# Third layer of a four-layer recurrent network: where the second half's row scatters and the third group's output norm stand in program order

## The diff under test

First, each of the second half's 16 scatters of rows waits for one more opened expert tile (its first matmuls are done): the first for one, the last for sixteen. Before, all 32 scatters went out without such a wait. Second, on VectorE the residual of group 1 and the output norm of group 2 stand between attention steps 13 and 14, and no longer behind step 16.

```diff
-ATT_ROUTE, ATT_EXPERTS, ATT_HALVES = 3, 8, 10
+
+ATT_ROUTE, ATT_EXPERTS, ATT_HALVES, ATT_LAST = 3, 8, 10, 14
@@ VectorE
             combine_out(0)
             combine_out(1)
-            steps(*range(ATT_HALVES, NT + 1))
+            steps(*range(ATT_HALVES, ATT_LAST))
+            add_residual(1)
             combine_out(2)
+            steps(*range(ATT_LAST, NT + 1))
             add_residual(0)
-            add_residual(1)
             combine_out(3)
             add_residual(2)
             add_residual(3)
@@ GpSimd
             def scatter_x(k):
                 for c in range(2):
                     for t in range(HALF_TILES * k, HALF_TILES * (k + 1)):
+                        if k == 1:
+
+                            pool.wait_ge(opened, 1 + HALF_TILES * c + t - HALF_TILES)
                         pool.indirect_dma_start(
                             out=K.x_slots[k], out_offset=bass.IndirectOffsetOnAxis(ap=K.place_i[:, c, t:t + 1], axis=0),
                             in_=K.xn[:, t, :], in_offset=None).then_inc(x_scattered[k], 16)
```

## The computation

```python
xn = _layernorm(x)
s = L2_attention(xn)            # causal, one head, 2048 x 2048
g = silu(L2_ffn(xn))
x = x + s * g

def per_group(xf, lw, lb):                                # four groups
    combine, dispatch = top2_dispatch(xf, Wg, C)
    h = moe_apply(xf, combine, dispatch, W1, b1)          # 24 experts, 128 -> 512
    h = relu(layer_norm(h, lw, lb))
    return moe_apply(h, combine, dispatch, W2, b2)        # 512 -> 128
out = ...                                                 # the groups' outputs, in the order of the tokens
return layer_norm(out + x, ln_out_w, ln_out_b)
```

## Baseline

| | |
|---|---|
| time, median of 3 | 2011.4 us (2007.44 to 2013.03) |
| profiled execution: time, span | 2016.86 us, 2015.1 us |
| busy share of the span: PE, DVE, ACT, POOL | 86%, 72%, 57%, 14% |
| third layer's scatters of rows (L1923) | 1130.5 to 1169.8 us of the span |
| last residual work of the third layer ends | 1403.2 us |

### Profiler output for the unedited kernel

The page is one execution under the profiler, slowest core; times in us unless marked ns, Lnnn a source line. Parts: engine busy times, 40 slices in busy tenths (PEclk is TensorE's granted clock), DMA queues, the critical chain, the costliest instruction groups (busy, mean ns, idle before and its releaser), DMA issues. The chain is left out here.

```text
span 2015.1 us, 45662 instructions
## 1 busy us (share of the span) xinstructions
PE 1723.3 (86%) x18649; PEld 844.0 (42%) x18649; DVE 1455.9 (72%) x2543; ACT 1144.1 (57%) x2249; POOL 288.2 (14%) x404
## 2 busy tenths in 40 slices
PE   4699999999999982789997798693779999999957
PEld 2222222232222322434444454682325555655546
DVE  5889999999999923664555607646778888889625
ACT  3278888888888890332222254352317766777734
POOL 1000000000000000000000435532012222111123
PEclk8799999999999996899998799896659999999978
DMA  4112111211111002100001469851411111111032
GB/s 135 36 53 63 53 49 63 70 61 50 49 57 41 11 3 68 59 1 0 0 0 36 173 208 336 242 177 56 164 37 34 30 32 36 32 31 31 13 80 80
DMA packets 67936, 138.45 MB, mean 69 GB/s; under 512 B 16736, under 2 KB 34032, under 8 KB 63920
## 3 DMA queue, kind: packets, MB, share of 16 engines
q1 hardware_dynamic: 52728, 105.21, 16.6%
q0 software_dynamic: 14704, 29.47, 4.8%
q10 hardware_dynamic: 296, 0.85, 0.1%
HBM read 86.38 MB, written 48.71 MB: 67 GB/s over the span
## 5 line engine op out<-in xcount | busy, mean ns | idle before, releaser
L758 ACT ACTIVATE heads_probs<-heads_pS 128x512 f32<-128x512 f32 (+3 forms) x1664 | 854.4, 571 | 220.5 <-PE heads_pS L635 211.8
L781 DVE TENSOR_REDUCE heads_run_max<-heads_pM 128x1 f32<-128x1024 f32 x512 | 598.5, 1217 | 50.3 <-PE heads_pM L659 48.2
L635 PE MATMUL heads_pS<-heads_qs,heads_ks 75*32 75x512 bf16 (+3 forms) x6656 | 615.3, 371 | 12.1 <-ACT heads_probs L758 8.6
L699 PE MATMUL heads_pO<-heads_probs,heads_vh 128*32 128x512 f32 (+2 forms) x3328 | 442.2, 570 | 1.5 <-ACT heads_probs L758 1.4
L785 DVE TENSOR_REDUCE heads_run_max<-heads_pM 128x1 f32<-128x512 f32 (+3 forms) x640 | 349.8, 603 | 50.2 <-PE heads_pM L635 46.2
L635 PEld LDWEIGHTS heads_pS<-heads_qs,heads_ks 75*32 75x32 bf16 x6656 | 192.4, 95 | 290.5 <-ACT heads_probs L758 152.6
L635 PE MATMUL heads_pM<-heads_ks,heads_qs 72*32 72x512 bf16 (+3 forms) x2560 | 282.6, 368 | 9.9 <-DMA heads_qs<-k_parts_dram 8.9
L659 PE MATMUL heads_pM<-heads_ks,heads_qs 64*128 64x512 bf16 x512 | 182.7, 394 | 43.8 <-DVE heads_run_max L781 29.8
L607 POOL DMA_DIRECT2D k_head_out_dram<-heads_ot x128 | 66.5, 526 | 933.7 <-DVE heads_ot L806 676.9
L659 PE MATMUL heads_pM<-heads_kd,heads_qd 64*128 64x512 bf16 x512 | 182.8, 395 | 0.0
L635 PEld LDWEIGHTS heads_pM<-heads_ks,heads_qs 72*32 72x32 bf16 x2560 | 102.6, 97 | 99.1 <-DVE heads_run_max L785 47.6
(11 more groups left out here) (358 smaller groups left out, 2134.2 us busy)
## 6 DMA issues: line engine op xcount, KB each, us to landing
second_w<-in_L_W_dram SPq DMA_DIRECT2D x12, 1024.0 KB, 10.1
k_hid_slots_dram<-k_zeros SPq DMA_DIRECT2D x8, 1152.0 KB, 4.9
k_h_slots_dram<-second_work SPq DMA_DIRECT2D x48, 192.0 KB, 3.1
second_work<-k_hid_slots_dram SPq DMA_DIRECT2D x48, 192.0 KB, 3.9
k_parts_dram<-proj_part SPq DMA_DIRECT2D x12, 512.0 KB, 3.8
heads_qs<-k_parts_dram SPq DMA_DIRECT2D x64, 96.0 KB
heads_ks<-k_parts_dram SPq DMA_DIRECT2D x60, 96.0 KB
k_x_slots_dram<-k_zeros SPq DMA_DIRECT2D x3, 1152.0 KB, 4.4
```

The lines of the kernel that those rows point to most:

```text
L635: mm = pe.matmul(out[cols, :], still[:, cols], moving, start=start, stop=stop)
L699: mm = pe.matmul(pO[k * 32:k * 32 + VW, int(second), o:BLK], vh[c][:, t, :], probs[u % 2][:, k * BLK + o:(k + 1) * BLK], start=first_chunk ...
L758: act.activation(probs[u % 2][:, k * BLK + c0 - b * BLK:(k + 1) * BLK], pS[:, slot, 0:c1 - c0], ACT.Exp)\
L781: dve.reduce_max(run_max[:, i, blocks[0][0] // 2:blocks[0][0] // 2 + 1], both.rearrange("p k c -> p (k c)"), AX.X).then_inc(taken, 2)
```

## Expected

TensorE was taken to pace the expert tiles and VectorE the later attention stretch; +2.5 us and +0.7 us sum to +3.2 us (0.16%, no change by the 0.3% bound), giving 2014.5 us, range 2009.0 to 2019.0.

## Timing with the edit

New time over old: 1.0037, so close to no change.

| | before | after |
|---|---|---|
| median of 41 runs each | 2013.0 us (2006.2 to 2020.6) | 2021.6 us (2013.1 to 2028.1) |
| span of the profiled execution | 2015.1 us | 2019.3 us |
| ratio, 95% interval | | 1.0037 [1.0029, 1.0045] |

The account below looks back on a forecast made before the run.

Parts of the forecast that it names:

- +2.5 us for the expert tiles: Third layer's expert tiles: tile 19 wants tile 15's buffer before its late store lands; +2.5 us, handed on to the gathers.
- +0.7 us for the order on VectorE: Third layer's second stretch, after VectorE's thirteenth attention step: 5.6 us replace 4.9, so +0.7 us.
- the scatters' time and SyncE's wait: Second half's last scatter issued at 1184.4 us, landed near 1186.6; SyncE, wanting it at 1182.78, stands about 4 us.
- nothing was released sooner: Expert tiles: first loads of rows wait only for the first half's unmoved scatters, so nothing on the path starts sooner.
- VectorE wait 0.9 us for a scaled attention row: After VectorE's thirteenth step, ending 1371.8 us: it waits for the ACT row at 1372.31, +0.9 us.
- 4.7 us for the last three attention steps: Steps 14 to 16 behind the norm, nothing beside them: 4.7 us, as from 1373.53 to 1378.23 before.
- the chain of steps was moved and not hidden: Attention steps 14 to 16 on VectorE's path: now behind the norm with nothing beside them, 4.7 us still paid.
- the strongest slower case: Scatters land after 5.2 us, buffers absorb nothing, about 7 us plus 0.7 us reaches the end: 2019 us; slower 0.17.

## Afterwards

### Why the kernel became slower, and where the prediction was wrong

The prediction was 2014.5 us: +2.5 us for the expert tiles and +0.7 us for the order on VectorE, together +3.2 us or 0.16%, with a range of 2009.0 to 2019.0. Measured over 41 runs each it is +7.4 us (5.8 to 9.1), a ratio of 1.0037. Expert tiles are counted from 0 in what follows.

**The main cause.** The second half's last scatter of rows was moved from about 4 us to about 19 us behind the first expert tile. SyncE's queue holds both the loads of those rows and the stores of the tiles' outputs, in program order, and the first such load stands behind the fifteenth store. It waited for the scatter, and all stores behind it with it. The outputs have four buffers; tile 19 found none free, TensorE stood for 2.81 us, and the next tiles ran at half clock. At GpSimd's first gather of the stored rows, on which the rest of the layer hangs, the delay was 5.5 us. With the scatters' waits alone the delay there is 5.5 us, with a single late scatter out of sixteen 5.3 us, and with all sixteen late but the loads put behind the stores of tiles 17 and 18, 1.0 us. Of the 6.0 us that the layer lost in the trace, 5.0 came before VectorE's attention step 10 and are this cause; 1.0 came behind it and is the order on VectorE. With the scatters' waits alone the layer lost 6.0 us, with the new order on VectorE alone 0.7 us.

**Right: the scatters' time and SyncE's wait.** The prediction put the last scatter's issue 19.0 us behind tile 0 and SyncE's wait at about 4 us. Measured: 19.2 us, and the loads went out 21.4 us behind tile 0's eviction instead of 17.4, 4.0 us later.

**Right in kind: nothing was released sooner.** The first loads of rows had waited only for the first half's scatters, and the pace of the first tiles did not change: tile 18 was evicted 21.1 us behind tile 0 before and after. No trace shows a gain from spreading the scatters out.

**Wrong: "I take +2.5 us for the expert tiles."** This is the term that failed: it measured +6.2 us at tile 23 and +5.5 us at the first gather. It priced the wait for a buffer and put the slower matmuls behind the wait at nothing, without a reason. The wait itself was sized nearly well: tile 19 was evicted 25.35 us behind tile 0 instead of 22.14, +3.2 us. What was not in the sum is what the wait does to TensorE. From the pair of tile 21 to the pair of tile 24 it took 3.57 us before (1188.41 to 1191.98) and 6.74 us after (1190.55 to 1197.29), +3.2 us more, with the granted clock at 0.50, the 1.2 GHz level, after 2.81 us in which TensorE did nothing. Tile 23 was thus 6.2 us late. From the issue of its store to the first gather it took 3.1 us in place of 3.8, which left 5.5. Filling the wait with unused matmuls kept the clock at 1.00 and the way from tile 21 to tile 24 at 3.6 us. The Trainium skill, page "TensorE: Matmul & The Clock Gate", section "HAM oscillation — how this bites in real kernels", tells of the same thing: a wait for a transfer long enough to let the clock drop makes the matmuls behind it start cold. The trace agrees: behind a wait for stores, pairs took 2.02 us against 1.02, so that this stop was paid twice.

The kernel before already showed it, 55 us behind tile 0, where ScalarE waited 4.15 us for the buffer of a later tile; in PE's timeline:

```profile
1219.98 2.02 PE L1635 MATMUL second_banks<-second_w,second_xT 128*96 128x512 f32 x2 [2.94 <-ACT second_work L1705]
...
1222.22 1.91 PE L1635 MATMUL second_banks<-second_w,second_xT 128*96 128x512 f32 x2
```

From 1220 to 1226 us its granted clock was 0.50. So that such a stop can be followed by matmuls at half clock could have been read before the change was priced.

**Nearly right, by two errors that cancel in part: "+0.7 us" for the order on VectorE.** Measured +1.0 us between attention step 10 and the layer's end, alone and in the whole change. The prediction had VectorE wait 0.9 us for a scaled attention row before the second group's residual; it took the wrong row of ScalarE's, one step too late, and VectorE stood for 0.2 us. And it carried over 4.7 us for the last three attention steps; they took 5.6 us (1387.10 to 1392.74). TensorE had stood for 9.7 us while VectorE did the norm, and ran them at a granted clock of 0.50 instead of 1.00. That the clock accounts for all of the 0.9 us is argued and not shown: no run kept it up there. The judgement that the chain of steps was moved and not hidden held: VectorE had only about 1.5 us of work in those 5.6 us.

**The range.** Its upper end of +7.6 us from the median before allowed for a wait of 7 us and unbuffered stores, but gave it as the strongest slower case and not as a likely one. The time landed at 2021.6, beyond 2019.0. Part of this is the sample: the three runs before had a median of 2011.4, 41 runs have 2013.0. Moved up by these 1.6 us the range would end at 2020.6 and still miss it.

**Left open.** The traces show +6.0 us at the layer's end, the runs 7.4 us with an interval that begins at 5.8. Whether there is a further microsecond that one trace of each does not show wasn't tried. Between identical code, the stretch from tile 0 to attention step 10 differed by about one microsecond from one trace to another (196.8 us in the whole change, 198.0 us with the scatters alone), so the split of five to one is good to about that. Further stops of TensorE behind the first gather fall differently in each trace: the one of 2.94 us at half clock in the kernel before has two of 1.53 and 1.83 us at full clock in its place after, and one of 2.71 us later on.

### What to carry to other kernels

Before moving a producer later, look up which in-order queue waits for it and what stands behind that wait in the same queue: here a load that was itself not urgent held up the stores whose buffers the tiles needed. Count a stop of TensorE with the matmuls that follow it at half clock: here a stop of 2.8 us made the tiles 6.2 us late. Look for such stops in the trace that is already there. And where two or three engines hand steps to each other in turn, work of one of them put between the steps is hidden only if the others go on meanwhile: here they stood, and the last three steps took 5.6 us instead of 4.7.

### What the runs showed of the hardware

The granted clock fell from 1.00 to 0.50 at a stop of 2.81 us without a matmul (2.77 us with the single late scatter), and it was back at 1.00 for the pair that began at 1197.29: the four pairs took 2.02, 1.92, 1.67 and then 1.02 us. The load on the DMA engines had no part in it: with 0.92 of their time taken the clock stayed at 1.00 as long as TensorE had work. The length of the stop alone does not tell what follows it. With the late scatters and later loads, a stop of 2.32 us was followed by a pair of 1.92 us. With the order on VectorE alone, a stop of 3.70 us was followed by a pair of 1.10 us and only then by one of 2.02, and one of 2.30 us by four transposes in 0.66 us, their time at full clock. The stops of 1.53 and 1.83 us in the whole change left the pairs at 1.10 us.
